# Reordering the feed-forward work inside the first two periods of a token-mixing block

**Profile.** How to read it: one execution, slowest core, us unless ns; L and a number is a source line. 1 busy time by engine, 2 the same in 40 slices (tenths; PEclk the granted TensorE clock), 3 DMA queues, 4 the chain that set the end, 5 groups by cost and what they waited for, 6 DMA issues and landing times. The chain is left out here.

```text
span 483.2 us, 6923 instructions
## 1 busy us (share of the span) xinstructions
PE 354.2 (73%) x2345; PEld 218.5 (45%) x2345; DVE 275.8 (57%) x677; ACT 237.4 (49%) x419; POOL 182.8 (38%) x342
## 2 busy tenths in 40 slices
PE   1769796999999999988899846868474201799900
PEld 1334443475656565554555513544333200588800
DVE  4756464758586775856576394579777630122314
ACT  1748575659494867733534256653634200543300
POOL 3042518263544537872530130004342273035440
PEclk9979899899999999987999997959585555899965
DMA  8500000000000000000000084000000003333227
GB/s 163 141 1 0 2 0 2 1 1 0 2 1 1 0 3 1 2 0 1 1 0 2 6 254 182 1 1 32 18 29 15 7 14 79 69 109 119 89 78 210
DMA packets 32257, 19.80 MB, mean 41 GB/s; under 512 B 12146, under 2 KB 29955, under 8 KB 31840
## 3 DMA queue, kind: packets, MB, share of 16 engines
q1 hardware_dynamic: 26128, 14.92, 10.9%
q0 software_dynamic: 1920, 2.89, 2.0%
q10 hardware_dynamic: 4176, 1.57, 1.3%
HBM read 12.12 MB, written 8.29 MB: 42 GB/s over the span
## 5 line engine op out<-in xcount | busy, mean ns | idle before, releaser
L601 DVE TENSOR_TENSOR at_attn<-at_sim,at_attn 128x1024 f32<-128x1024 f32 x64 | 75.2, 1217 | 21.0 <-ACT at_attn L455 20.7
L455 ACT ACTIVATE at_attn<-at_sim 128x1024 f32<-128x1024 f32 x64 | 62.2, 1026 | 43.2 <-PE at_sim L239 42.9
L256 PE MATMUL at_av<-at_attn,at_v_raw 128*64 128x256 f32 x512 | 68.9, 416 | 2.1 <-DVE at_v_raw L592 2.1
L1221 POOL DMA_INDIRECT mo_slots<-ro_rows,ro_put x32 | 33.8, 1057 | 83.5 <-DVE ro_put L1561 75.0
L732 POOL TENSOR_TENSOR at_osq<-at_ob 128x512 f32<-128x512 f32 x32 | 34.1, 1069 | 61.4 <-ACT at_ob L463 60.8
L239 PE MATMUL at_sim<-at_q,at_k 32*128 32x256 f32 x512 | 45.4, 422 | 12.1 <-DVE at_attn L601 10.2
L256 PEld LDWEIGHTS at_av<-at_attn,at_v_raw 128*64 128x64 f32 x512 | 36.6, 148 | 29.8 <-issue 15.1
L592 DVE TENSOR_TENSOR at_v_raw<-at_v_raw,at_key_factor 128x1024 f32<-128x1024 f32 x16 | 20.8, 1302 | 38.0 <-POOL at_key_factor L752 38.0
L239 PEld LDWEIGHTS at_sim<-at_q,at_k 32*128 32x128 f32 x512 | 26.8, 191 | 28.9 <-DVE at_attn L601 16.0
L1680 POOL DMA_INDIRECT mo_answers<-mo_ye,mo_to x24 | 22.8, 951 | 40.4 <-DVE mo_ye L1780 35.5
L205 PE MATMUL at_misc<-at_w_v,at_xnT 128*128 128x512 f32 x64 | 35.2, 651 | 0.7 <-ACT at_sq_v L433 0.6
(11 more groups left out here) (244 smaller groups left out, 653.1 us busy)
## 6 DMA issues: line engine op xcount, KB each, us to landing
mo_w<-in_L_ffn_w SPq DMA_DIRECT2D x16, 256.0 KB, 3.4
mo_answers<-mo_zero SPq DMA_DIRECT2D x2, 1024.0 KB, 12.7
mo_got<-mo_answers SPq DMA_DIRECT2D x8, 256.0 KB, 5.1
mo_slots<-mo_empty SPq DMA_DIRECT2D x1, 1440.0 KB, 10.0
mo_xe<-mo_slots SPq DMA_DIRECT2D x5, 256.0 KB, 4.4
x_res<-in_L_attn_tokens SPq DMA_DIRECT2D x4, 256.0 KB, 3.4
out<-x_res ACTq DMA_DIRECT2D x4, 256.0 KB, 2.9
at_w_v<-in_L_attn_Wkv ACTq DMA_DIRECT2D x1, 512.0 KB, 6.0
```

The lines of the kernel that those rows point to most:

```text
L256: last = mm(av[e * DV:(e + 1) * DV, half * T:(half + 1) * T], v_raw[b % 2][:, j, h * DV:(h + 1) * DV], attn[(2 * Q + half) % 4][:, e, j, : ...
L455: nc.scalar.activation(attn[n % 4][:, :, :, :].rearrange("p e j t -> p e (j t)"), sim[half][:, :, :], ACT.Relu).then_inc(relu_ready, 1)
L601: v.tensor_tensor(r, sim[half][:, :, :], r, ALU.mult).then_inc(attn_ready, 1)
L1221: g.indirect_dma_start(moe.slots, bass.IndirectOffsetOnAxis(put[k][:, t:t + 1], 0), rows[:, t, :], None, bounds_check=SLOTS - 1, oob_is_er ...
```

**Starting point.**

| | before |
|---|---|
| median of 3 executions | 485.72 us |
| profiled execution, its own time | 485.18 us |
| span of the profiled execution | 483.2 us |
| TensorE matmuls busy | 354.2 us (73%) |
| VectorE busy | 275.8 us (57%) |
| ScalarE busy | 237.4 us (49%) |
| GpSimd busy | 182.8 us (38%) |
| first running maximum of period 0 starts at | 278.35 us |
| first running maximum of period 1 starts at | 299.12 us |

**Reference program.**

```python
x = x + attention(layernorm(x))
h = silu(layernorm(x) @ wg.T) * (layernorm(x) @ wu.T)     # FFN: gates, ups, gated rows
x = x + h @ wd.T                                          # FFN: down
K, V, R = mix(layernorm(x)) @ (Wk, Wv, Wr)                # mixing block
wkv = running weighted mean of V with weights exp(K)      # stabilised by a running maximum
x = x + (sigmoid(R) * wkv) @ Wo
x = x + experts(layernorm(x))                             # top 2 of 8, with a capacity
```

**Modification.** In periods 0 and 1 the ups are issued between the projections on TensorE; the third up of period 1 stands behind `logit`. The gated rows are computed on VectorE behind the running maximum, behind `states` and behind `total` (ahead of `gate`). The down product is issued right behind the next chunk's k projection, ahead of `count` and `output`. Its rows are added, with their statistics, in `add_hidden` behind `finish` (and in period 1 behind `shift`), ahead of `choose` and `place`; before, that stood in `variances` of the next period. In period 0 the second chunk's normalisation on ScalarE goes to the front, and `output` goes between the gates of chunk 3. The first-norm statistics of the last chunk go to the attention phase's tail, and their inverse deviations to the front of the middle phase.

```diff
@@ attention_phase, vector
             ahead.inverse_deviations(link, ahead.of_mix, 2 * TPC, 3 * TPC, ahead.ln_ready)
             residual(last, m1)
+            first_statistics(CHUNKS - 1)
@@ mid_phase, tensor: period(c)
                 if c <= LAST:
                     subtract_max(c)
-                    project_v(c)
-                    project_r(c)
                 if hidden:
                     ahead.up(pe, c + 2, 0, u_bank[:, :])
+                if c <= LAST:
+                    project_v(c)
+                if hidden:
+                    ahead.up(pe, c + 2, 1, u_bank[:, :])
+                if c <= LAST:
+                    project_r(c)
                 if behind:
                     transpose_m(c - 1)
                     logit(c - 1)
+                if hidden:
+                    ahead.up(pe, c + 2, 2, u_bank[:, :])
                 if ahead_of:
                     transpose_w(c + 1)
-                if hidden:
-                    ahead.up(pe, c + 2, 1, u_bank[:, :])
-                if ahead_of:
                     project_k(c + 1)
                 if c == LAST:
                     output(c)
                 if hidden:
-                    ahead.up(pe, c + 2, 2, u_bank[:, :])
+                    ahead.down(pe, c + 2, yf_bank[:, :])
                 if formed(c + 3):
                     transpose_f(c + 3)
                     ahead.gate(pe, c + 3, 0, g_bank[:, :])
                 if behind:
                     count(c - 1)
+                if c < LAST:
+                    output(c)
                 if formed(c + 3):
                     ahead.gate(pe, c + 3, 1, g_bank[:, :])
-                if hidden:
-                    ahead.down(pe, c + 2, yf_bank[:, :])
-                if formed(c + 3):
                     ahead.gate(pe, c + 3, 2, g_bank[:, :])
-                if c < LAST:
-                    output(c)
@@ mid_phase, scalar: period(c)
                 behind, ahead_of = c > 0, c < LAST
+                if c == 0:
+                    ahead.normalize_w(act, 1)
                 if c <= LAST:
                     weigh(c)
                 if behind:
                     seeds(c)
                 if c <= LAST:
                     gate(c)
+                if c == 0:
+                    ahead.copy_w(act, 1, xt[:, :])
+                if formed(c + 3):
+                    ahead.normalize_f(act, c + 3)
                 if behind:
                     normalize_m(c - 1)
                     copy_m(c - 1)
                 if c <= LAST:
                     invert(c)
                     open_gate(c)
-                if ahead_of:
+                if behind and ahead_of:
                     ahead.normalize_w(act, c + 1)
                     ahead.copy_w(act, c + 1, xt[:, :])
                 if formed(c + 3):
-                    ahead.normalize_f(act, c + 3)
                     ahead.copy_f(act, c + 3, xt[:, :])
@@ mid_phase, vector
+            def add_hidden(c):
+
+                ahead.add_ffn(dve, c, yf_bank[:, :])
+                dve.wait_ge(xf_added, c + 1)
+                ahead.statistics(link, ln, 2 * c * TPC, c)
+
             def variances(c):
 
-                f, m = c + 1, c - 1
-                if formed(f):
-                    ahead.add_ffn(dve, f, yf_bank[:, :])
+                m = c - 1
                 dve.wait_ge(out_done, m + 1)
                 ahead.add(m, out_bank(m)[:, :], xw_added)
-                if formed(f):
-                    dve.wait_ge(xf_added, f + 1)
-                    ahead.statistics(link, ln, 2 * f * TPC, f)
                 dve.wait_ge(xw_added, m + 1)
@@ mid_phase, vector: period(c)
                 running_max(c)
                 if c:
                     variances(c)
-                else:
-                    ahead.statistics(link, ahead.of_ffn, LAST * TPC, LAST)
-                    link.done(ahead.averages(link, ahead.of_ffn, LAST * TPC, TILES))
-                    ahead.inverse_deviations(link, ahead.of_ffn, LAST * TPC, TILES, ahead.ln_f_ready)
+                if hidden:
+                    ahead.hidden(dve, c + 2, 0, u_bank[:, :])
                 states(c)
+                if hidden:
+                    ahead.hidden(dve, c + 2, 1, u_bank[:, :])
                 if c:
                     inverse_deviations(c)
                 total(c)
+                if hidden:
+                    ahead.hidden(dve, c + 2, 2, u_bank[:, :])
                 gate(c)
-                if hidden:
-                    ahead.hidden(dve, c + 2, 0, u_bank[:, :])
                 finish(c)
                 if c:
                     shift(c - 1)
                 if c == LAST:
                     variances(c + 1)
                     inverse_deviations(c + 1)
                 if hidden:
-                    ahead.hidden(dve, c + 2, 1, u_bank[:, :])
+                    add_hidden(c + 2)
                 if c:
                     choose(c - 1)
-                if hidden:
-                    ahead.hidden(dve, c + 2, 2, u_bank[:, :])
-                if c:
                     place(c - 1)
 
+            ahead.inverse_deviations(link, ahead.of_ffn, LAST * TPC, TILES, ahead.ln_f_ready)
             dve.wait_ge(consts, 3)
```

**Forecast.** Neither period bound by one busy engine, but by waits between VectorE, ScalarE and TensorE. Period 0's minus 4.4 us is lost in period 1; `weigh` at 340.1 against 333.97 us, plus 6.1, carried to the end: 491.7 us, range 488.5 to 494.5.

**Outcome.** New time over old: 1.0259, so slower.

The changed kernel takes 498.62 us, the median of 10 executions (496.59 to 500.3), against 485.84 us for the kernel before (484.34 to 487.74): a ratio of 1.0259, 95% interval 1.0237 to 1.0281. It is slower by 12.8 us. The spans of the two profiled executions are 497.8 and 483.2 us, so they stand 14.6 us apart.

The account below looks back on a forecast made before the run.

Parts of the forecast that it names:

- two waits of VectorE: Period 1: about 4 us for the third up behind the logits, then idle from 322.7 to 330 us for the down product.
- the stretch behind the running maximum: End of period 1: `weigh` was to follow the scan by about 2.5 us (3.03 before), at 340.1 us.
- The step that failed: Period 0: second gate's wait shorter, `weigh` of period 1 at about 303.7 us instead of 308.11, minus 4.4 us.
- the moved statistics cost nothing in the tail: Attention phase's tail: the statistics moved there were claimed to add no time.
- the second gate: Period 0: its wait was counted shorter with the down product and the normalising of chunks 1 and 3 pulled forward.
- Later periods are unchanged: Periods behind period 1: no change of their own; they carry the plus 6.1 us to the end.
- The rival named in the prediction: Period 1: third up not held behind the logits, down ends early, period 0's gain survives: about 482 us; faster given 0.07.

**Why the prediction was wrong.**

The prediction was 491.7 us, range 488.5 to 494.5 us, against 485.72 us before; measured were 498.62 us. Its direction held, its range did not. (Its own terms, 485.72 + 6.1, make 491.8 us.) The change meant to gain time in period 0 and was forecast to lose more of it in period 1. The spans of the two profiled executions, 483.2 and 497.8 us, are 14.6 us apart, and 6.1 were forecast. Of the 8.5 us that were not, 4.6 arose between the start of the middle phase (the one with the mixing periods) and period 1, 0.9 in period 1, 1.4 in period 2, and 1.6 ahead of these stretches and behind them, where nothing is put down to the change.

**The main cause of the slowdown, as predicted in kind and nearly in size:** in period 1 the change put the FFN's results on VectorE ahead of work that other engines waited for. From one `weigh` (ScalarE's first operation of a period) to the next, period 1 grew from 25.86 to 37.26 us, by 11.4 of these 14.6 us. The prediction had 36.4 us, from two waits of VectorE: about 4 us for the third up product, which TensorE computes behind the logits (4.42 us in the trace), and 7.3 us for the down product, whose rows are added ahead of `choose`, the routing's choice of experts (7.63 us). Both were shown by undoing them one by one: with the third up put ahead of the logits alone, period 1 took 33.57 us, and the kernel 492.77 us; with `choose` put ahead of the added rows alone, 33.47 us and 494.05 us. With both put ahead, the down product and its rows back behind `count` and `place` too, and the memsets of the next point moved, period 1 took 23.77 us and the kernel 480.94 us. That period 1 was sized 0.9 us too small comes from the stretch behind the running maximum: it led to `weigh` in 3.87 us, not about 2.5, as `output` and the subtraction took 2.05 and 1.88 us, one behind the other, at a granted clock of 0.53; before, they took 1.06 and 1.02 us at a clock of 1.00, and the whole step 3.03 us. The steps ahead of it took 0.5 us less than forecast.

**The step that failed:** the prediction put `weigh` of period 1 at about 303.7 us, a gain of 4.4 us, with the words that the moved statistics cost nothing in the tail. In the tail of the attention phase no cost can be seen: the middle phase began at 274.77 to 277.46 us in the six kernels with the statistics there, and at 276.09 us before. The other half of the move, the inverse deviations at the front of the middle phase, ahead of the first running maximum, had no term in the sum. It cost 5.0 us: from the phase's start, ScalarE's first table load there, to the first `weigh`, 4.80 us became 9.78 us. The twelve operations on 128x4 values and the one that makes the shifts, 2.5 us when nothing disturbs them, took 6.3 us, because two of them stood still until GpSimd's memsets of 2.36 and 1.83 us were over. The late running maximum left TensorE idle for 5.53 us, and its next two matmuls ran at a granted clock of 0.52 in 2.08 us, where before they took 1.13 us behind an idle time of 1.43 us. With the memsets moved behind the first running maximum, and nothing else changed, the thirteen operations took 2.5 us, the first `weigh` came 4.98 us behind the phase's start, and the kernel took 492.65 us, 6.0 us less.

The other half of that step was right: from the first `weigh` to the second the change saves 4.82 us (27.22 to 22.40 us), 3.2 us of it ahead of the load of the SiLU table (15.44 us behind `weigh`, before 18.61) and 1.7 us between the gates, where the third SiLU (the prediction speaks of the second gate) waits 1.28 us for its gate instead of 2.94, as the down product no longer stands ahead of that gate. That the first part comes from the earlier normalisations was not tried by itself. Without the stall in front of it the gain is 5.6 us (21.60 us). So with the memsets out of the way `weigh` of period 1 comes 26.6 us behind the phase's start, against 32.0 us before, a gain of 5.4 us where the prediction had 4.4; with the memsets in the way it comes at 32.2 us, and the whole gain is eaten up.

**"Later periods are unchanged":** nearly. Period 2 took 25.23 us instead of 23.81. All of that lies between the running maximum of period 3 and its `weigh` (2.48 us before, 3.91 us after), where `output` took 2.05 us instead of 1.13 and the subtraction 1.92 us instead of 1.13. The granted clock of this stretch was 0.50, and 1.00 before; what made it fall in the one and not in the other kernel was not tried. The profiled execution also spent 1.1 us more in the expert stage, but the other kernels, whose expert stage is the same, lie between 75.8 and 77.9 us, so this is not put down to the change.

**The rival named in the prediction,** that the third up is not held behind the logits and the time ends near 482 us, was not what happened with the order given: the wait was there. The kernel that put that up ahead of the logits, `choose`, `count` and `place` ahead of the down product's rows, and the memsets behind the first running maximum measured 480.94 us.

**What to carry to other kernels.**

Before small work is moved into a gap, look at what the other engines do in that gap, and not only at whether its own engine is idle: VectorE had idle time at the phase's front, but GpSimd's memsets were in it, and a 0.17 us operation became one of 2.46 us. An operation that takes longer at one place than others of its kind and shape, as one `tensor_scalar` of before did (0.89 us and not 0.17, beside a GpSimd operation), is the sign to look for. Where an engine runs its stream in order, work that waits for a late result belongs behind all that others wait for and that is ready; here `gate`, `finish`, `choose` and `place` were ready or nearly so, and stood 4.42 us behind the third up and 7.63 us behind the down product. An overlap that pays in one period (22.40 us instead of 27.22) may cost in the next (37.26 instead of 25.86) when that period has other work to do, so each period is to be costed by itself.

**What was not expected of the hardware.**

A `tensor_scalar` on VectorE stood still for as long as a memset on GpSimd, although the two have no data in common: 2.46 and 1.74 us, each to within 0.03 us of a memset's end, and 0.17 us with the memsets elsewhere. It is not so for every operation: in the kernel before, the scan of the running maximum (1.26 us) and the statistics (0.84 us) ran during the same memsets of 2.36 and 1.81 us, and took no longer than in periods without any (1.26 and 0.87 us). At the start of the middle phase the kernel before could therefore not show this price: no `tensor_scalar` met a memset there. But its trace shows it elsewhere, for one in the tail of the attention phase, in the same kind of computation, beside another GpSimd operation:

```profile
233.77 1.05 POOL L732 TENSOR_TENSOR at_osq<-at_ob 128x512 f32<-128x512 f32 x1
233.96 0.89 DVE L70 TENSOR_SCALAR ah_lf_rstd<-ah_lf_rstd 128x8 int32<-128x8 int32 x1
```

The same `tensor_scalar` takes 0.17 us in the trace of the kernel after, where that GpSimd operation starts 0.5 us behind its end; here it ended 0.03 us after that operation (234.85 against 234.82 us). So the price could have been read before the change was made. And the profile counts the stall as busy time, so it is found by the mean of one operation, not by the idle time before it.
